# Rounding both weights on ScalarE, and another split of the second norm between GpSimd, ScalarE and VectorE

### What does this kernel compute?

```python
def layernorm(x):
    m = mean(x, -1); v = var(x, -1)
    return (x - m) / sqrt(v + 1e-5)

def attention(queries, keys, values):         # queries = layernorm(x); keys = values = ctx
    q, k, v = queries @ Wq + bq, keys @ Wk + bk, values @ Wv + bv     # k, v zero-padded to 2048
    qf, kf = rfft(q over time), rfft(k over time)
    corr = irfft(qf.real * kf.real - 1j * qf.imag * kf.imag)
    weights, delay = top_k(mean over heads of corr, 15)
    return sum_k softmax(weights)[k] * roll(v, delay[k]) @ Wo + bo

def quantize_w8(w, axis):                     # one scale for each column / row
    scale = 127 / max|w|;  return clip(round(w * scale), -128, 127) / scale

def quantize_a16(x):                          # one scale for the whole tensor
    scale = 32767 / max|x|;  return clip(round(x * scale), -32768, 32767) / scale

def ffn(x):
    hidden = gelu(quantize_a16(x) @ quantize_w8(W_in, axis=0) + b_in)
    return quantize_a16(hidden) @ quantize_w8(W_out, axis=1) + b_out

x = x + attention(layernorm(x), ctx, ctx)
x = x + ffn(layernorm(x))
```

### What was edited?

Rounding of both weights goes from VectorE to ScalarE, in pairs of pieces: two Identity activations with the scale and +12582912 as bias, then two with -12582912. Four pairs of W_in stand around the copies of the gramian, two of W_out before the placing of `BUT`, two after the exponentials. VectorE keeps the row maxima; that of W_in is now ahead of its XD copies. The transposes of the rounded W_in (WB) move from the row of short steps to behind IV. In the second norm GpSimd makes the reciprocal roots of the first three quarters (before: of the third), ScalarE normalises all four blocks of each, and VectorE takes `largest(0)` and `largest(1)` between statistics. The first context load is split in two, the table IB moves from ScalarE's queue to SyncE's, and two `keep_clock` counts change.

```diff
-        ACT_SHARE = (2, 3, 3, 2)
+        ACT_SHARE = (4, 4, 4, 2)
-            for i in range(4):
+            for h in range(2):
+                sp.dma_start(cx[0:NC, 512 * h:512 * h + 512], c3[:, 512 * h:512 * h + 512]).then_inc(ld_half[h], 16)
+            for i in range(1, 4):
...
+            sp.dma_start(tb("IB"), tab[:, at["IB"][0]:at["IB"][1]]).then_inc(S["ld_ib"], 16)
...
-            pool.wait_ge(S["var_ready"], 5)
-            q = slice(8, 12)
-            chain(g.tensor_scalar(ve, mv[:, q, 1], 1e-5, None, ALU.add))
...
+            for k in range(3):
+                q = slice(4 * k, 4 * k + 4)
+                pool.wait_ge(S["var_ready"], 3 + k)
+                chain(g.tensor_scalar(ve, mv[:, q, 1], 1e-5, None, ALU.add))
...
+                g.tensor_scalar(nmr[:, q], nmr[:, q], -1.0, None, ALU.mult).then_inc(S["rs2_ready"], 1)
+                pool.wait_ge(S["rs2_ready"], k + 1)
...
-            act.dma_start(tb("IB"), tab[:, at["IB"][0]:at["IB"][1]]).then_inc(S["ld_ib"], 16)
...
+            def quantise(w3, scales, to, f):
+                for k in range(2):
+                    ins_ = a.activation(wtmp[:, k], w3[:, f + k, :], ACT.Identity, bias=posM, scale=scales[:, f + k:f + k + 1])
+                link(ins_)
+                for k in range(2):
+                    ins_ = a.activation(to[:, f + k, :], wtmp[:, k], ACT.Identity, bias=negM)
+                link(ins_)
+                return ins_
+
+            act.wait_ge(S["ss1_ready"], 1)
+            quantise(win3, ss1, winq_t, 0)
             for i in range(4):
                 filled(act, "GR", i)
                 for j in (0, 1):
@@ -450,13 +469,17 @@
                     ins_ = a.copy(gram[q, 4 * i:4 * i + 4, :],
                                   bank("GR", i).rearrange("p (g c) -> p g c", g=4)[q, :, q])
                 ins_.then_inc(S["gram_a"], 1)
+                if i < 2:
+                    quantise(win3, ss1, winq_t, 2 * i + 2)
+            quantise(win3, ss1, winq_t, 6)
+            a.copy(warm[:, 1:2], one).then_inc(S["wt_ready"], 1)
             filled(act, "WVO", 0)
             a.copy(wvo[:].rearrange("p h n -> p (h n)"), bank("WVO", 0)).then_inc(S["wvo_ready"], 1)
             filled(act, "BVO", 0)
             a.copy(bvo[:], bank("BVO", 0)[:, 0:D]).then_inc(S["bvo_ready"], 1)
-            for i in range(2):
-                filled(act, "WB", i)
-                a.copy(winq[:, i, :], bank("WB", i).bitcast(bf16)).then_inc(S["winq_ready"], 1)
+            act.wait_ge(S["ss2_ready"], 1)
+            for f in range(0, 4, 2):
+                quantise(wou3, ss2, woutq, f)
...
+            for f in range(4, 8, 2):
+                quantise(wou3, ss2, woutq, f)
+            a.copy(warm[:, 1:2], one).then_inc(S["woutq_ready"], 1)
...
-                act.wait_ge(*(S["rs2_ready"], 1) if k == 2 else (S["rs_ready"], 4 if k == 3 else 3))
+                act.wait_ge(*(S["rs2_ready"], k + 1) if k < 3 else (S["rs_ready"], 3))
...
-            deviation(0, 2)
             normalise(0)
+            for i in range(2):
+                filled(act, "WB", i)
+                a.copy(winq[:, i, :], bank("WB", i).bitcast(bf16)).then_inc(S["winq_ready"], 1)
             normalise(1)
             transposed(0)
+            normalise(2)
             deviation(3, 4)
-            normalise(2)
             transposed(1)
             normalise(3)
             transposed(2)
...
+            dve.wait_ge(S["ld_win"], 16)
+            win3 = wraw[:, 0:2048].rearrange("p (f d) -> p f d", f=8)
+            link(v.tensor_reduce(wx, win3, AX.X, ALU.max, apply_absolute_value=True))
+            link(v.tensor_scalar(wx, wx, 1e-8, None, ALU.max))
+            link(v.reciprocal(ss1, wx))
+            v.tensor_scalar(ss1, ss1, 127.0, None, ALU.mult).then_inc(S["ss1_ready"], 1)
+
             for k in range(1, 8, 2):
...
-            link(v.reciprocal(ss1, wx))
-            link(v.tensor_scalar(ss1, ss1, 127.0, None, ALU.mult))
-            for f in range(8):
-                link(v.tensor_scalar(wtmp, win3[:, f, :], ss1[:, f:f + 1], MAGIC, ALU.mult, ALU.add))
-                link(v.tensor_scalar(winq_t[:, f, :], wtmp, MAGIC, None, ALU.subtract))
-
...
-            def quantise_out(f):
-                link(v.tensor_scalar(wtmp, wou3[:, f, :], ss2[:, f:f + 1], MAGIC, ALU.mult, ALU.add))
-                link(v.tensor_scalar(woutq[:, f, :], wtmp, MAGIC, None, ALU.subtract))
...
-                for f in range(2 * i, 2 * i + 2):
-                    quantise_out(f)
+                if i == 0:
+                    dve.wait_ge(S["ld_wout"], 16)
+                    wou3 = wraw[:, 2048:4096].rearrange("p (f d) -> p f d", f=8)
+                    link(v.tensor_reduce(wom, wou3, AX.X, ALU.max, apply_absolute_value=True))
+                    link(v.tensor_scalar(wom, wom, 1e-8, None, ALU.max))
+                    v.tensor_reduce(wg, wom, AX.X, ALU.max).then_inc(S["wom_ready"], 1)
+                    link(v.reciprocal(ss2, wom))
+                    v.tensor_scalar(ss2, ss2, 127.0, None, ALU.mult).then_inc(S["ss2_ready"], 1)
...
             def largest(k):
                 dve.wait_ge(S["y_a"], k + 1)
-                dve.wait_ge(S["y_d"], k + 1)
+                if k == 3:
+                    dve.wait_ge(S["y_d"], 1)
                 return v.tensor_reduce(ym[:, k:k + 1], y3[:, 4 * k:4 * k + 4, :].rearrange("p b d -> p (b d)"), AX.X,
                                        ALU.max, apply_absolute_value=True)
 
             statistics(0)
             statistics(1)
-            roots(0, 2, 3)
-            normalise(0)
-            normalise(1)
             statistics(2)
             largest(0)
             statistics(3)
-            dve.wait_ge(S["rs2_ready"], 1)
-            normalise(2)
-            roots(3, 4, 4)
+            largest(1)
+            roots(3, 4, 3)
             normalise(3)
-            largest(1)
             largest(2)
             link(largest(3))
             v.reduce_max(am, ym, AX.X).then_inc(S["am_ready"], 1)
...
-            keep_clock(0, 16)
+            keep_clock(0, 18)
...
-                if h == 0:
+                if h == 0 and bq:
...
                 for k in range(4):
+                    if i == 0 and k % 2 == 0:
+                        pe.wait_ge(ld_half[k // 2], 16)
...
-            pe.wait_ge(S["identb_ready"], 1)
-            for h in range(2):
-                o = take_bank(pe, "WB", h).bitcast(bf16)
-                for f in range(8):
-                    last = t.transpose(o[:, 128 * f:128 * f + 128], winq_t[:, f, 128 * h:128 * h + 128], identb[:])
-                done(last)
...
+            pe.wait_ge(S["identb_ready"], 1)
+            pe.wait_ge(S["wt_ready"], 1)
+            for h in range(2):
+                o = take_bank(pe, "WB", h).bitcast(bf16)
+                for f in range(8):
+                    last = t.transpose(o[:, 128 * f:128 * f + 128], winq_t[:, f, 128 * h:128 * h + 128], identb[:])
+                done(last)
+
             for i in range(8):
                 pe.wait_ge(S["y_a"], i // 2 + 1)
-                pe.wait_ge(S["y_d"], i // 2 + 1)
+                if i >= 6:
+                    pe.wait_ge(S["y_d"], 1)
                 o = take_bank(pe, "TY", i)
...
-                    keep_clock(1 + i // 2, (20, 12, 6, 4)[i // 2])
+                    keep_clock(1 + i // 2, (14, 12, 6, 4)[i // 2])
...
+            pe.wait_ge(S["woutq_ready"], 1)
```

More of the change, by code:

```diff
@@ L155, in build @@
         winq_t = wraw[:, 0:1024].bitcast(bf16).rearrange("p (f d) -> p f d", f=8)
-        wtmp = scr[:, 3, 0:D]
+        wtmp = scr[:, 3, 0:2 * D].rearrange("p (n c) -> p n c", n=2)
         gram = scr[:, 0, 0:512].rearrange("p (g c) -> p g c", g=NG)
@@ L161, in build @@
         ins = sb("ins", [NS, NM])
-        sm = sb("sm", [128, 704])
+        sm = sb("sm", [128, 705])
         sq = [0]
@@ L167, in small @@
             return sm[0:p, sq[0] - n:sq[0]]
-        eps, one, posM, mhalf, ve = *(small(1) for _ in range(4)), small(4)
+        eps, one, posM, negM, mhalf, ve = *(small(1) for _ in range(5)), small(4)
         wqb = small(2)
@@ L200, in build @@
                  "xh_a xh_d steps_1 steps_ready dc_zero qt_ready wqk_ready wqb_ready dc_ready wvo_ready bvo_ready bvb_ready gram_a gram_d ab_ready own_ready "
-                 "mean_ready cand_ready v16_ready ex_ready eq_ready wn_ready "
+                 "ss1_ready ss2_ready wt_ready woutq_ready mean_ready cand_ready v16_ready ex_ready eq_ready wn_ready "
                  "w1_ready vh_ready mix_ready bt_ready w2_ready nm_ready os_a os_d tr_a x2_ready sd_ready "
@@ L207, in build @@
         ld_ctx = [sem(f"ld_ctx{i}") for i in range(4)]
+        ld_half = [sem(f"ld_half{i}") for i in range(2)]
         ld_xs = [sem(f"ld_x{i}") for i in range(4)]
@@ L213, in build @@
         order += [("QP", i) for i in range(8)] + [("XD", i) for i in range(8)]
-        order += [("GR", i) for i in range(4)] + [("UU", 0), ("WVO", 0), ("IN", 0), ("BVO", 0), ("WB", 0), ("WB", 1)]
```

(19 more changed lines are left out.)

### What does the profiler show before the change?

The page is one execution under the profiler, slowest core; times in us unless marked ns, Lnnn a source line. Parts: engine busy times, 40 slices in busy tenths (PEclk is TensorE's granted clock), DMA queues, the critical chain, the costliest instruction groups (busy, mean ns, idle before and its releaser), DMA issues.

```text
span 195.1 us, 2808 instructions
## 1 busy us (share of the span) xinstructions
PE 168.9 (87%) x1055; PEld 126.5 (65%) x1058; DVE 141.5 (72%) x303; ACT 105.9 (54%) x166; POOL 25.3 (13%) x30
## 2 busy tenths in 40 slices
PE   6799999982199897999979792989999997999991
PEld 4798446972199575799956382744444465888881
DVE  1006697479957767897229699579998779999974
ACT  3254339511002193142364635699989849999930
POOL 5400000200000020000000031000890001332000
PEclk9789999999559999999999998599999999999999
DMA  5999993000000000000000000000000000001215
GB/s 152 252 353 421 401 350 107 0 3 0 0 0 2 0 3 0 0 0 2 3 0 0 0 3 0 0 0 0 0 3 0 0 0 3 0 2 57 108 54 215
DMA packets 6140, 12.17 MB, mean 62 GB/s; under 512 B 560, under 2 KB 4016, under 8 KB 6000
## 3 DMA queue, kind: packets, MB, share of 16 engines
q1 hardware_dynamic: 5840, 11.85, 17.8%
q10 hardware_dynamic: 288, 0.16, 0.3%
HBM read 9.90 MB, written 2.10 MB: 62 GB/s over the span
## 4 chain that ended last, share of the span: by engine, by line
PE 70%; DVE 18%; ACT 5%; DMA 3%; issue 2%; DVEq 0%; SPq 0%
PE ps L1163 12%; PE ps L951 7%; PE ps L1138 7%; PE ps L1133 6%; PE ps L941 6%; PE ps L912 5%; PE ps L1073 4%; PE ps L963 4%; PE ps L974 3%; PE ps L1087 3%; DMA arena<-ctx_in_dram 3%; PE ps L1113 2%; PE ps L1062 2%; PE ps L1082 2%; DVE sm L766 2%
## 5 line engine op out<-in xcount | busy, mean ns | idle before, releaser
L1163 PE MATMUL ps<-woutq,arena 128*128 128x256 f16 x256 | 28.7, 273 | 1.3 <-ACT arena L559 0.7
L1163 PEld LDWEIGHTS ps<-woutq,arena 128*128 128x128 f16 x256 | 24.7, 98 | 5.3 <-ACT arena L559 1.5
L544 ACT ACTIVATE arena<-ps,colv,sm 128x512 f32<-128x512 f32 x32 | 23.7, 781 | 2.0 <-PE ps L1138 0.5
L866 DVE SCALAR_TENSOR_TENSOR arena<-scr,sm,arena 128x1024 f16<-128x1024 int16 x16 | 21.3, 1372 | 0.0
L845 DVE TENSOR_REDUCE sm<-arena 128x1 f32<-128x1024 f32 (+1 forms) x17 | 18.9, 1148 | 2.5 <-ACT arena L544 2.5
L1138 PE MATMUL ps<-arena,winq 128*128 128x512 bf16 x64 | 18.6, 379 | 0.1
L1133 PE MATMUL ps<-arena,winq 128*128 128x512 bf16 x61 | 17.9, 379 | 0.5 <-ACT arena L536 0.5
L559 ACT ACTIVATE arena<-arena,sm 128x1024 f16<-128x1024 f32 x15 | 16.4, 1134 | 0.0
L941 PE MATMUL ps<-wvo,arena 128*128 128x256 f32 x64 | 15.0, 385 | 0.0
L899 PE MATMUL ps<-ones 128*128 128x256 bf16 x90 | 13.8, 312 | 1.0 <-POOL ones L341 1.0
L951 PE MATMUL ps<-arena,wqk 128*128 128x512 f32 x32 | 14.0, 595 | 0.0
(11 more groups left out here) (213 smaller groups left out, 301.2 us busy)
## 6 DMA issues: line engine op xcount, KB each, us to landing
tabs<-tab_dram SPq DMA_DIRECT2D x1, 2416.0 KB, 19.4
arena<-x_dram SPq DMA_DIRECT2D x4, 512.0 KB, 11.1
out_dram<-arena SPq DMA_DIRECT2D x8, 256.0 KB, 2.1
arena<-ctx_in_dram SPq DMA_DIRECT2D x4, 448.0 KB, 7.2
arena<-winT_dram SPq DMA_DIRECT2D x1, 1024.0 KB, 18.7
arena<-wout_dram SPq DMA_DIRECT2D x1, 1024.0 KB, 20.1
arena<-wqT_dram SPq DMA_DIRECT2D x1, 256.0 KB, 9.2
arena<-wkT_dram SPq DMA_DIRECT2D x1, 256.0 KB, 9.2
```

Of the source, the lines that this page charges most:

```text
L544: a.activation(H[:, f, 512 * c:512 * c + 512], bank("M1", n), ACT.Gelu, bias=colv[:, 6 + f:7 + f], scale=sc1[:, f:f + 1]).then_inc(S["h_re ...
L866: v.scalar_tensor_tensor(out=part, in0=scr16[:, n % 4, :], scalar=rf[:, f:f + 1], in1=piece(Hhi, n), op0=ALU.mult, op1=ALU.subtract).then_ ...
L1163: return t.matmul(o[k // 2][:, 256 * (k % 2):256 * (k % 2) + 256], part[:, t0:t0 + 128], woutq[:, f, :], start=start, stop=stop)
```

### How long did it take before?

| | |
|---|---|
| time, median of 3 (lowest to highest) | 196.56 us (196.24 to 198.36) |
| the profiled execution: own time / span | 196.93 us / 195.1 us |
| busy: TensorE matmul, VectorE, ScalarE, GpSimd | 168.9 (87%), 141.5 (72%), 105.9 (54%), 25.3 (13%) us |
| chain of waits that ended last, by engine | TensorE 70%, VectorE 18%, ScalarE 5%, DMA 3%, issue 2% |
| mean granted clock of TensorE | 0.948 |

### What was predicted before the run?

TensorE, 87% busy, was taken to bound the kernel except where it waits. Gains of 7.9 us (gramian, after the give-back), 2.6 (norm) and 0.5 (context load) sum to 11.0: 196.56 - 11.0 = 185.6 us, range 183.0 to 189.5.

### Did it help?

Change in run time: -6.7%.

The changed kernel takes 184.38 us (182.48 to 187.76), the kernel before 196.53 us beside it: a ratio of 0.9332, 95% interval 0.923 to 0.9433. In a second comparison it was 185.33 us against 197.3 us, a ratio of 0.9403 (0.9341 to 0.9465). The forecast was 185.6 us.

What follows compares the result with a forecast made beforehand.

Steps and rivals of the forecast that it cites:

- main step: Gramian: with rounding on ScalarE nothing precedes VectorE's first bank copy; its product comes near 53 instead of 63.47, 10.4 us sooner.
- Rounding of W_out, the placing of `BUT` and a table load on ScalarE: Ahead of the exponentials: they are ready about 67.2, where VectorE wants them at 64.7, giving back 2.5 us.
- The sum has no other loss in the first half: First half: after the gramian's 10.4 us and the delay before the exponentials, 7.9 us of gain is left.
- GpSimd's roots and the new split of the normalising: Second norm: ScalarE becomes the limit, final maximum near 123 instead of 124.75; with earlier transposes and keep_clock, 2.6 us gained.
- The split context load: Loads at the start: splitting the context load gives about 0.5 us.

### Why was the prediction right, and where two of its terms were off?

The forecast of 185.6 us held (184.4 us measured), and so did its main step. **Main cause: VectorE's copy of the first gramian bank no longer stands behind 12 us of maxima and rounding.** Before, TensorE stood 7.75 us for that copy and then ran at half clock (0.77 granted over the stretch); without it the stretch from the first gramian matmul to VectorE's product fell from 22.69 to 12.07 us, of which 7.7 us are idle time and 2.9 us TensorE's busy time (14.90 to 12.02 us). With both roundings put back on VectorE in the old place the wait of 7.75 us came back and the stretch was 22.10 us. The prediction said 10.4 us; it was 10.62. It let the banks and steps run back to back at about 1.9 and 0.9 us each, which is their time at the fast clock, so the 2.9 us were in its sum although it never named the clock.

It was the order and not the engine. With both roundings on VectorE again, but in its idle gaps, the gramian stretch stayed at 12.08 us and the kernel took 181.09 us against 185.33 us for the changed one on the same chip. With the rounding left on ScalarE and only two pairs of W_out moved later, every stretch behind the start was as long as with VectorE's gaps, within 0.02 us (182.23 us, with a longer start). Nothing was gained by ScalarE as such: VectorE needed 0.72 us for each piece of 128x256, ScalarE 1.04 us (a pair in 2.07 us).

Term by term:

- *Rounding of W_out, the placing of `BUT` and a table load on ScalarE give back 2.5 us ahead of the exponentials.* This held: 2.02 us were given back. With two pairs of W_out moved to later idle time of ScalarE, VectorE's wait of 2.49 us was gone and the stretch was 11.33 us.
- *The sum has no other loss in the first half.* Here a step failed: behind that wait TensorE's clock fell from 2.4 to 1.2 GHz (granted 0.50 between 70 and 72 us), and the next stretch took 25.72 us instead of 24.19. With the wait removed, by any of three edits of the rounding (back in its old place on VectorE, in VectorE's gaps, two pairs later on ScalarE), the clock stayed at 1.00 and the stretch was 24.46 us. So the clock cost 1.3 of the 1.5 us; the other 0.27 us stay in all three, where the stretch ahead is 0.31 us shorter than before; their cause is open. I counted the wait as 2.5 us of time, but not what it does to the clock.
- *GpSimd's roots and the new split of the normalising give 2.6 us, with ScalarE as the new limit.* ScalarE did become the limit, but the norm gave 4.24 us: the term was too small by 1.6. The maximum comes 2.35 us earlier (25.29 to 22.94 us behind the first TR transpose), which the prediction put at 1.75. The rest is TensorE: before, it waited 3.77 us, fell to 0.50 and took up the finished maximum 1.8 us late; now 0.05 us late. With the norm alone put back the maximum was 25.29 us again but the clock stayed at 1.00, and the stretch was 26.95 us, so 2.4 us belong to the new split of the work and some 1.9 us to the rest of the change. That the moved WB units, by shifting banks and fillers, do this is argued from the two timelines; no run moved WB alone.
- *The split context load gives 0.5 us.* The first trace says 0.91, but this isn't settled: with the same loads the stretch was 38.95 to 42.02 us in seven traces. The only trace of before has 40.78, inside that, and it has a dip of the clock there (0.50 from 8 to 10 us) that the changed one has not. No run put the loads back alone.

The gain was 12.1 us in the traces against 11.0 forecast. Errors of -1.5 us (the stretch behind the exponentials) and +1.6 us (the norm) cancelled, which was luck; what is left is +0.2 (gramian), +0.5 (ScalarE's queue), +0.4 (start) and -0.1 us (feed-forward).

### What carries over to other kernels?

Where one engine waits for a copy of another, look at what stands in front of that copy in the program order. Moving the work into gaps of the same engine took the wait away as fully as giving it to another engine (the gramian stretch was 12.08 and 12.07 us). What made 181.1 against 185.3 us was where the moved work landed: follow it to the next thing that its new engine owes somebody, here the exponentials behind two pairs of rounding. And a wait of TensorE can cost more than its length: about 2 us of wait ahead of the delays' weights cost another 1.3 us at half clock. The copies of WB, moved to ScalarE's part of the norm, now take 1.80 us of the chain that ends last; no run tried another place for them.

### What I had not expected of the hardware

Behind a wait of TensorE of only 1.89 us, among short matmuls and with another of 0.77 us close behind, the granted clock went from 1.00 to 0.50, and a dip there stands in four traces of four; behind one of 1.52 us in the norm, with fillers in front, it stayed at 1.00. The length of the wait alone does not decide: at the start, ahead of the second quarter of the context, TensorE waited 1.90 to 2.36 us in five traces and the clock stayed at 1.00 behind it, and in a sixth it waited 2.43 us and the clock was 0.57 over the 4 us from 10 to 14. A piece of 128x256 with a scale per partition took 595 ns on ScalarE (mean of 16; two in a row 1.10 us), as long as the 588 ns of a 128x512 copy from PSUM. For such a size "VectorE: DVE Perf Modes" of the Trainium skill ("The TRN2 errata") gives 224 cycles and one for each element on ScalarE at 1.2 GHz, which makes an estimate of 400 ns; the measured duration is half as long again, and the measurement decides. The second operation of a pair, without the scale per partition and with 16-bit output, took 502 ns (mean of 8).

And the start varies: with the same loads TensorE could go on with the second quarter of the context at 7.65 us in one trace and at 9.29 in another, and needed 5.82 or 7.25 us for the 48 matmuls; together that moved the first gramian matmul by 3.1 us. The longer time is that of the dip just named (0.57 against 1.00 from 10 to 14 us); that the start comes later is the wait for the context's data, and why it varies is open. The kernel before, the changed one, and the two extremes (both roundings back on VectorE, then two pairs of W_out later):

```profile
6.29 9.01 PE L912 MATMUL ps<-tabs,arena 112*128 112x128 f32 x64 [1.94 <-DMA arena<-ctx_in_dram]
```

```profile
8.55 5.84 PE L929 MATMUL ps<-tabs,arena 112*128 112x128 f32 x48 [2.06 <-DMA arena<-ctx_in_dram]
```

```profile
7.65 5.82 PE L929 MATMUL ps<-tabs,arena 112*128 112x128 f32 x48 [1.07 <-DMA arena<-ctx_in_dram]
```

```profile
9.29 7.25 PE L929 MATMUL ps<-tabs,arena 112*128 112x128 f32 x48 [2.43 <-DMA arena<-ctx_in_dram]
```
